# Adding the output bias to the residual rows in the second head group of a batch instead of the first

### Which function is being tuned?

```python
def quat_linear(x, W, b):          # A[b,t,c,w] = xs[c] @ W[w] + b[w], combined with signs
    ...
q = quat_norm(quat_linear(x, qW, qb)); k = quat_norm(quat_linear(x, kW, kb)); v = quat_linear(x, vW, vb)
scores = einsum('bthd,bshd->bhts', q_, k_) * Dh ** (-0.5) + mean(sin(J[:T])) * 0.1
attn = softmax(scores, axis=-1)                      # 16 heads of 16, T = 1024
out = einsum('bhts,bshd->bthd', attn, v_).reshape(B, T, D)
x = _layernorm(x + quat_linear(out, oW, ob))         # x is [16, 1024, 256]
x = _layernorm(x + ffn(x))                           # shared and routed experts
```

### What does the change do?

The condition on the bias additions is `hg == 1` in place of `hg == 0`. The eight additions of a batch, and the wait for the rows' load ahead of them, then stand in GpSimd's order behind the v copies and the split of x of the second head group, and ahead of the v copies of the third. The load itself is issued where it was.

```diff
                 if pairs_ahead(hg, edge):
                     split_x(g + 5, (hg + 1) % 2)
-                if hg == 0:
+                if hg == 1:
                     pool.wait_ge(y_loaded, b * 16 + 16)
                     for s in range(ST):
                         nc.gpsimd.tensor_tensor(ysb[:, par, s], ysb[:, par, s], bo[:], ALU.add).then_inc(y_biased, 1)
```

### Where does the old version spend its time?

The page is one execution under the profiler, slowest core; times in us unless marked ns, Lnnn a source line. Parts: engine busy times, 40 slices in busy tenths (PEclk is TensorE's granted clock), DMA queues, the critical chain, the costliest instruction groups (busy, mean ns, idle before and its releaser), DMA issues. The chain is left out here.

```text
span 3802.2 us, 72202 instructions
## 1 busy us (share of the span) xinstructions
PE 3574.0 (94%) x27674; PEld 1585.8 (42%) x27674; DVE 2776.0 (73%) x7453; ACT 2534.1 (67%) x2967; POOL 1027.0 (27%) x1690
## 2 busy tenths in 40 slices
PE   2799999999999999999999659999999999999998
PEld 1233333333333333333332136666666666666665
DVE  8678778877887788778873357776777777777776
ACT  0799999999999999999999623333333333333332
POOL 4332333333333323332331122222222211122220
PEclk7899999999999999999999879999999999999999
DMA  3333333333333333333331143333333433333331
GB/s 82 70 70 70 71 81 82 70 71 81 82 66 75 82 79 62 81 81 80 62 79 34 47 87 90 90 90 90 90 90 90 90 90 90 90 85 87 85 85 48
DMA packets 600887, 296.85 MB, mean 78 GB/s; under 512 B 482384, under 2 KB 583392, under 8 KB 600544
## 3 DMA queue, kind: packets, MB, share of 16 engines
q1 hardware_dynamic: 575024, 222.10, 26.6%
q0 software_dynamic: 18432, 67.12, 7.6%
q10 hardware_dynamic: 7088, 3.02, 0.3%
HBM read 140.14 MB, written 34.60 MB: 46 GB/s over the span
## 5 line engine op out<-in xcount | busy, mean ns | idle before, releaser
L409 ACT ACTIVATE prob<-psS 128x1024 f32<-128x1024 f32 x2048 | 1945.8, 1026 | 191.0 <-PE psS L707 180.3
L719 PE MATMUL psO<-prob,v_stat 128*32 128x512 f32 x8192 | 1093.1, 606 | 30.7 <-ACT prob L409 30.7
L1081 ACT ACTIVATE sig<-psG,unscale 128x512 f32<-128x512 f32 x384 | 263.9, 687 | 877.2 <-PE psG L1372 876.8
L707 PE MATMUL psS<-qk 64*128 64x512 f16 x4096 | 776.2, 385 | 50.3 <-DMA qk<-parts 26.5
L707 PEld LDWEIGHTS psS<-qk 64*128 64x128 f16 x4096 | 197.1, 93 | 1035.2 <-ACT prob L409 958.9
L1158 DVE TENSOR_TENSOR hid<-hid 128x512 f16<-128x512 f32 x384 | 294.3, 766 | 415.5 <-ACT hid L1060 415.5
L1372 PE MATMUL psG<-xT,w_f 128*128 128x512 f16 x2304 | 561.5, 380 | 23.3 <-DVE w_f L1152 23.3
L1384 PE MATMUL psD<-w_f,hid 128*128 128x256 f16 x4608 | 565.6, 273 | 0.9 <-DVE hid L1158 0.9
L1372 PE MATMUL psU<-xT,w_f 128*128 128x512 f16 x2304 | 560.0, 379 | 0.0
L1384 PEld LDWEIGHTS psD<-w_f,hid 128*128 128x128 f16 x4608 | 450.8, 98 | 134.8 <-DVE hid L1158 1.2
L1372 PEld LDWEIGHTS psU<-xT,w_f 128*128 128x128 f16 x2304 | 225.6, 98 | 272.2 <-issue 0.6
(11 more groups left out here) (189 smaller groups left out, 3462.7 us busy)
## 6 DMA issues: line engine op xcount, KB each, us to landing
spread<-comb_rows POOLq DMA_DIRECT2D x128, 512.0 KB, 10.4
x_tile<-in_L_attn_x SPq DMA_DIRECT2D x64, 256.0 KB, 3.4
y<-in_L_attn_x SPq DMA_DIRECT2D x16, 1024.0 KB, 7.1
x<-y SPq DMA_DIRECT2D x16, 1024.0 KB, 4.3
x_scaled<-x SPq DMA_DIRECT2D x32, 512.0 KB, 15.5
xb<-x SPq DMA_DIRECT2D x32, 512.0 KB, 11.0
out<-yb SPq DMA_DIRECT2D x32, 512.0 KB, 2.9
qk<-parts SPq DMA_TRANSPOSE x128, 4.6
```

The costliest lines, as they stand in the source:

```text
L409: nc.scalar.activation(prob[:, n % 8, :], psS[:, n % 2, :], ACT.Exp, scale=DH ** -0.5 / (QS * QS)).then_inc(exp_done, 1)
L707: mm = pe.matmul(psS[:, n % 2, 512 * e:512 * e + 512], qk[r, par, 1, pair, P * s:P * s + P], qk[r, par, 0, pair, 512 * h:512 * h + 512], s ...
L719: mm = pe.matmul(psO[32 * j:32 * j + 32, h, :], vstat[:, s, j].rearrange("p a d -> p (a d)"), prob[:, (4 * s + 2 * h + j // 2) % 8, 512 * ...
L1081: nc.scalar.activation(sig[:, c % 2, :], psG[:, c % 2, :], ACT.Silu, scale=unscale[:, 0:1]).then_inc(sig_done, 1)
```

### What were the times without the change?

| what | value |
|---|---|
| median of 3 runs | 3806.19 us (3799.41 to 3807.53) |
| profiled execution, its own time | 3803.89 us |
| its span | 3802.2 us |
| granted TensorE clock, mean | 0.977 of full speed |
| busy: PE / DVE / ACT / POOL | 94% / 73% / 67% / 27% of the span |
| ACT exponentials, L409 | x2048, 1945.8 us, idle before them 191.0 us |
| POOL bias additions, L383 | x128, 720 / 732 / 958 ns (min, median, max) |
| POOL idle before L383, for the load of `y` | 153.2 us, 16 times |

### What did the forecast say?

ScalarE's exponentials set the pace in attention, TensorE almost full; waits beyond what two score buffers cover stop ScalarE too. About 13 batches at 2.4 to 2.5 us gain 33 us: 3773 us expected, range 3765 to 3788.

### Faster or slower?

Run time went down by 1.0%.

The changed kernel took 3764.6 us (median of 3 runs, 3763.3 to 3765.24) against 3806.19 us before: a ratio of 0.9891, and 0.9897 with a 95% interval of 0.9878 to 0.9917 over the runs that are compared. The spans of the two profiled executions, 3802.2 and 3761.5 us, differ by 40.7 us.

The account below looks back on a forecast made before the run.

Parts of the forecast that it names:

- The copies behind the bias are late, and TensorE is what waits: Second head group: TensorE's first product idles 2.41 us for GpSimd's v copies, ScalarE then 2.15 us; 30.7 us in all.
- Wait and sums together: First head group: moving 5.73 us of bias and the load wait frees GpSimd by about 1030, some 14 us early.
- No new wait behind the moved sums: Second group: bias until 1069.6, five copies end near 1071.3, before TensorE's need near 1077; VectorE needs rows only in the third.
- The strongest counter-argument, VectorE held by GpSimd: Moved adds hold VectorE 5.7 us, about 3 us slack: 43 us lost against 33 gained, 3816 us; slower 0.03.
- the size of the gain: Second-group waits: 30.7 / 2.41, about 13 of 16 batches, at 2.4 to 2.5 us each; 30 to 36 us, taken as 33.

Follow-up runs that it names:

- sums of the bias alone: Changed kernel plus, in the first head group, the load wait and eight sums of bias with bias into an unread buffer: 3783.21 us, ratio 0.9945.
- sums of the rows: Changed kernel plus, in the first head group, the load wait and eight sums of residual rows with bias into an unread buffer: 3803.72 us, ratio 0.9996.

### Why was the prediction right, and where its size was off?

**The main cause.** In the kernel before GpSimd came too late with the v copies of the second head group of each batch. It first waited about 9.6 us for the residual rows, then added the bias for 5.73 us, and the first copy was done 1.5 to 2.5 us after TensorE could have used it, in 15 of the 16 batches. TensorE waited 30.7 us in all ahead of its products with these copies, ScalarE's exponentials, which set the pace, stopped with it, and 35.5 of the 40.7 us by which the spans differ lie there: in the 15 intervals from GpSimd's split of x in the first head group of a batch to that in the second, which hold these waits. With the sums moved the wait is 0.5 us. Putting the wait for the rows and eight sums of the same operands back into the first group, the sums into a buffer nobody reads, brought 3803.7 us against 3804.0 us for the kernel before.

**"The copies behind the bias are late, and TensorE is what waits": right.** The trace puts that wait down to ScalarE's exponentials. What told the true releaser was that TensorE's product started 0.1 us after the first copy ended, and the runs confirmed it: the exponentials stayed as they were, the copies came earlier, and the wait went.

**Wait and sums together: right, and sharper than forecast.** Either one alone is harmless. With the load issued ahead of the turn of x, and so landed before the split ended, the kernel with all sums in the first group took 3764.4 us. With the wait kept there and the sums moved it took 3764.0 us. With half of the sums moved, 3763.5 us. All equal the changed kernel's 3764.6 us to within about 1 us, which is less than a kernel's own runs differ. The cost is the lateness past TensorE's need, and below that the runs show none.

**"No new wait behind the moved sums": right.** In the batch shown in the trace the sums ended at 1049.6, six copies followed at once, and the last two waited for TensorE.

**The strongest counter-argument, VectorE held by GpSimd: the mechanism is real, its price is not.** The prediction feared up to 5.7 us of delay against 3 us of slack. In the batch read, the delay was 3.0 us (11.36 against 8.36 us for the same steps), since only some of VectorE's steps were held, and VectorE's idle time right behind them was 3.52 us before (1.38 and 2.14). 0.61 us was left, so this gain seems to have had little room on that side; no run tried more sums.

The Trainium skill (SBUF — State Buffer, "SBUF: two separate sides") calls the port pair that GpSimd and VectorE share "an exclusive lock, not a bandwidth split", taken by a GpSimd operation or by a VectorE operation in a two-port mode or with two SBUF inputs (the latter only against a GpSimd operation that reads SBUF), for the whole instruction. By that rule, the trace agrees in two of three kinds of steps: small steps with two SBUF inputs stretched from 0.3 us to about the length of GpSimd's instruction beside them (0.7 us), and the addition with one input in PSUM took 0.68 us with and without sums beside it. Two int32 steps with a single SBUF input stretched as well (0.23 to 0.64 us and 0.30 to 0.67 us); whether they ran in a two-port mode no run shows.

**What was off is the size of the gain, 33 us against 41.6.** The prediction divided the 30.7 us of waits by the one it had seen, 2.41 us, and multiplied 13 batches by 2.4 to 2.5 us again. That gives back the total of the waits, 31 to 33 us; the 36 us at the upper end of its gain has no term behind it. In fact it was 15 batches (the last has no split ahead of its sums and no such wait), with waits of 1.49 to 2.54 us, 30.2 us in all.

The term that is missing is what a wait brings with it beyond its own length. Against the changed kernel, the 15 intervals (from GpSimd's split in the first head group to that in the second) lost 35.5 us for these 30.2 us, 1.18 for 1, and the granted clock of TensorE tells where the surplus lies. In four batches it fell to 1.2 GHz (0.5) right behind the wait. There the interval was 3.25 us longer for 2.12 us of wait (means), and the interval behind it was longer too, by 0.24 to 0.81 us. In the other eleven it was 2.04 us for 1.98 us, and the interval behind was the same to within 0.02 us. Together that puts about 6 us of the loss on the clock (an estimate: four times 1.13 and the four intervals behind, 1.8 us). The kernels with unused sums agree. With sums of the bias alone the clock fell behind none of the 15 waits, and the intervals lost 17.1 us for 16.2 us; with sums of the rows it fell behind five, and they lost 37.9 us for 32.0 us.

The remaining 5 us of the difference between the spans lie in other intervals (1.8 us of them in the four just named), in the start and in the tail. There runs vary anyway: from the end of the last exponential to the end of VectorE's last step of attention it took 22.8 us before, 20.3 us after, and 19.7 to 22.1 us in the runs with the load earlier, the wait left and the sums halved. It was the shorter, the longer TensorE's clock stayed up behind that exponential (4.3 us before, 9.7 us after, 5.6 to 12.2 us in those runs). That part isn't shown to come from the change.

### What carries over to other kernels?

An engine far from busy (GpSimd, 27%) can set the pace through the order of its own queue: ask when its next product is needed and what it must first wait for, not how much it does. Here such a cost had a threshold, so an earlier load, half of the work moved, or all of it moved were worth the same, and the least of them would do. A total of waits is not to be divided by a single one: read the wait of every repetition, and take the growth of the period, which here was 1.03 to 1.05 times the wait where TensorE kept its clock, and 1.18 times with the batches in which it did not.

### What did the runs show of the hardware?

**A GpSimd sum of the bias with itself is faster than one of the rows with the bias.** `bo + bo` took 0.61 us for 128x256 in the median, `y + bo` 0.73 us, with the same shape and engine and with writes to the same buffer. That reading one tensor twice is the reason isn't shown.

**The same idle time may or may not cost TensorE its clock.** Windows of the kernel before, around two waits of nearly the same length (2.54 us until 537.26, then 2.49 us until 917.77); PE, PEld, DVE, ACT, POOL busy, then PEclk:

```profile
537.00:539.00 2.00, 1.74 (x20) 0.77 (x22) 0.00 (x0) 0.31 (x1) 2.00 (x13) 1.00 0.00 0
539.00:541.00 2.00, 2.00 (x22) 0.77 (x20) 1.59 (x3) 1.75 (x3) 0.41 (x3) 1.00 0.00 0
```

```profile
917.00:919.00 2.00, 1.23 (x8) 0.19 (x8) 0.00 (x0) 0.00 (x0) 2.00 (x12) 0.80 0.00 0
919.00:921.00 2.00, 2.00 (x20) 1.01 (x16) 0.00 (x0) 1.02 (x1) 0.93 (x6) 0.50 0.00 0
```

Behind the first the clock stayed at 2.4 GHz, and the interval between GpSimd's splits around it was 2.60 us longer than 31.16 us. Behind the second it fell to 1.2 GHz (0.50), and the interval was 3.88 us longer. In the changed kernel, without these waits, the intervals from the first to the second group are equal within 0.2 us. From its rise at the start of attention to the last exponential the clock fell only behind such a wait: behind four of 15 in the kernel before (1.94 to 2.49 us long), behind five of 15 with the unused sums of the rows (1.96 to 3.31 us), and behind none of 15 with the unused sums of the bias (0.31 to 1.90 us). The kernels in which it fell also varied more from run to run, 10.1 us over seven runs of the kernel before and 8.5 us over ten with unused sums of the rows, against 1.9 to 5.6 us over the three or four runs of each of the others; that the clock is the reason isn't shown.
